# Sharing copies, squares and casts between ScalarE and VectorE, and taking each inverse square root as one GpSimd power

## The edit

Each step of the plan may now have a time on VectorE, one on ScalarE and one on GpSimd. The plan gives ScalarE the copies out of PSUM, the squares, and some casts, wide copies and row scalings, when ScalarE would be free long enough before its next exponential and VectorE is behind (`help_step`); otherwise VectorE does them. Each inverse square root becomes one power of -0.5 on GpSimd (`pool_step`, `root`), which waits for VectorE's step ahead of it and is waited for by the one behind it. The rows of a norm are scaled in one broadcast multiplication on VectorE, or tile by tile on ScalarE. The pacing constants of the plan differ: the feed-forward layer is rationed from 20 to 360 us of planned time in place of 60 to 260, and local attention is held back until all global groups have been chosen from chunk 1 on, not from chunk 2 on. The last addition of a chunk is turned round: the sum with the feed-forward part is made ahead of the local output, which is added last. Waits go through a class that leaves out those already known to hold.

```diff
 SCRATCH = 7 - sum(SETS)
 RING = 18
 LOCAL_BUFS = 2
-LATE_LOCAL = NC - 2
+LATE_LOCAL = NC - 3
 PV_COLS = 256
 
 PE_SEEN, ACT_SEEN, DVE_SEEN, POOL_SEEN, DMA_SEEN = 0.25, 0.2, 0.08, 0.12, 0.1
 MODE_SWITCH = {"qk": 0.107, "pv": 0.14, "full": 0.1}
-PATIENCE = 0.7
+PATIENCE = 0.3
+HELP_LATE, HELP_BUSY = -0.3, 0.3
+POW_FIXED, POW_EACH, POOL_CONSTANTS = 0.4, 0.01, 9.0
 F32_TURN, F16_TURN = 0.27, 0.06
-FFN_FROM, FFN_TO = 60.0, 260.0
-QK_RANK, PV_RANK = 1.25, 1.4
-BLOCK_PACE, KEYS_LEAD = 0.45, 30.0
+FFN_FROM, FFN_TO = 20.0, 360.0
+QK_RANK, PV_RANK = 1.25, 1.8
+BLOCK_PACE, KEYS_LEAD = 0.5, 40.0
 X_LOADED = (4.8, 5.6, 6.3, 7.0)
...
-    final = [("final", c) for c in range(NC)]
+    final = [("sum", c) for c in range(NC)]
...
+def act(n):
+    return 0.18 + n / 1200
+
+
+def by_tile(n):
+
+    return n * (act(P) + 0.09)
+
...
-def dve_ops(item):
...
+def power(n):
+    return POW_FIXED + POW_EACH * n
+
+
+def rope_steps(nt):
+    n = nt * (QC + KC)
+    small, q, k = 0.16 + n / 8 / 960, n * 4 // 5, n // 5
+    made = [(one(n), (), act(n)), (one(n), ()), (one(n), (SQUARES,)), (small, (REDUCE,)),
+            (None, (3,), None, power(n // 8)), (one(n // 2), ()), (one(n // 2), ()), (one(n), (1, 5, 6))]
+    return made + [(one(q), (ADD, ROOT)), (one(k), (ADD, ROOT)), (two(k), (K_NORMED,), act(k)),
+                   (two(q), (Q_NORMED,), act(q)), (one(k), (K_HIGH,)), (four(8 * 2 * k), (K_HIGH, K_LOW), act(8 * 2 * k)),
+                   (one(q), (Q_HIGH,)), (four(2 * q), (Q_HIGH, Q_LOW), act(2 * q))]
+
+
...
+    def help_step(self, t, wanted):
+
+        found, others = [], 0
+        for name in self.chains:
+            item, op = self.dve_next(name)
+            if item is None:
+                continue
+            mine = self.reader.get(item) == "ACT"
+            step = steps(item)[op]
+            others += 2 if mine else step[0] is not None and self.step_ready(item, op, "DVE") <= t
+            if self.reader.get(item, "ACT") == "ACT" and len(step) == 3 and self.step_ready(item, op, "ACT") <= t and t + step[2] <= wanted + HELP_LATE:
+                found.append((self.pressing(name, item, "ACT"), name, item, op))
+        if not found or (others < 2 and self.free["DVE"] <= t + HELP_BUSY):
+            return False
+        _, name, item, op = min(found, key=lambda x: x[0])
+        self.order["ACT"].append((item, op))
+        self.free["ACT"] = t + steps(item)[op][2]
+        self.step_made(name, item, op, self.free["ACT"] + ACT_SEEN)
+        if pe_parts(item):
+            self.reader[item] = "ACT"
+        return True
+
+    def pool_step(self, t):
+        found = []
+        for name in self.chains:
+            item, op = self.dve_next(name)
+            if item is not None and len(steps(item)[op]) == 4 and self.step_ready(item, op, "POOL") + POOL_SEEN <= t:
+                found.append((self.pressing(name, item, "POOL"), name, item, op))
+        if not found:
+            self.times += [self.step_ready(item, op, "POOL") + POOL_SEEN for item, op in map(self.dve_next, self.chains)
+                           if item is not None and len(steps(item)[op]) == 4]
+            return False
+        _, name, item, op = min(found, key=lambda x: x[0])
+        self.order["POOL"].append((item, op))
+        self.free["POOL"] = t + steps(item)[op][3]
+        self.step_made(name, item, op, self.free["POOL"] + POOL_SEEN)
+        self.free["POOL"] += POOL_CONSTANTS if len(self.order["POOL"]) == 1 else POOL_SEEN
+        return True
...
-                sp.wait_ge(dve_done, made("final", c))
+                sp.wait_ge(dve_done, made("wo", "local", c)[0])
...
+            def root(item, op):
+
+                kind, k, c = item
+                n = SIZES[c]
+                for signal, count in seen.before(item, op):
+                    pool.wait_ge(signal, count)
+                if kind == "norm" and k == "global":
+                    of = small[k][0][:, 0:2 * n].rearrange("p (a t) -> p a t", a=2)
+                    return nc.gpsimd.tensor_tensor(rs[:, :, chunk(c)], of,
+                                                   minus_half[:, 0:2 * n].rearrange("p (a t) -> p a t", a=2), ALU.pow)
+                n = n if kind == "norm" else n * (NH + NKV)
+                return nc.gpsimd.tensor_tensor(small[k][1][:, 0:n], small[k][0][:, 0:n], minus_half[:, 0:n], ALU.pow)
+
+            pool.wait_ge(consts_ready, 2)
+            root(*ORDER["POOL"][0]).then_inc(roots_done, 1)
...
+            pool.wait_ge(roots_done, 1)
             order(nc.gpsimd.memset(V["local"][:], 0.0))
             for i in range(2):
                 half = slice(KW * i, KW * (i + 1))
@@ -835,6 +1062,10 @@
                 if i < RG - 1:
                     order(last)
             last.then_inc(consts_ready, 1)
+            pool.wait_ge(consts_ready, 6)
+            for n, (item, op) in enumerate(ORDER["POOL"][1:], 1):
+                pool.wait_ge(roots_done, n)
+                root(item, op).then_inc(roots_done, 1)
 
         @block.scalar
...
+            def scaled(to, of, factors, n):
+                for t in range(n):
+                    last = nc.scalar.activation(to[:, t, :], of[:, t, :], ACT.Copy, scale=factors[:, t:t + 1])
+                return last
+
+            def shared(item, op):
+
+                kind = item[0]
+                if kind in COPIES:
+                    before_copy(act, seen, item, op)
+                    to, of = copied(item, op)
+                    return nc.scalar.copy(to, of)
+                if kind == "rope":
+                    _, k, c = item
+                    for signal, count in seen.before(item, op):
+                        act.wait_ge(signal, count)
+                    if op > SQUARES:
+                        to, of = copied(item, op)
+                        return nc.scalar.copy(to, of)
+                    for i in range(n_proj(c)):
+                        for signal, count in seen.step(("proj", k, c, i), 0):
+                            act.wait_ge(signal, count)
+                    flat = raw[k][:, 0:SIZES[c]].rearrange("p t n -> p (t n)")
+                    return nc.scalar.activation(squares_of(k, SIZES[c] * (QC + KC)), flat, ACT.Square)
+                if kind == "xn":
...
+                                           mv[:, chunk(c), 0:1].to_broadcast([P, n, D]), ALU.subtract)
+                return by_row(xr["global"][:, 0:n, :], xn[:, chunk(c), :], rs[:, 1, chunk(c)], n)
+
+            def by_row(to, of, factors, n):
+                wide = factors.rearrange("p (t a) -> p t a", a=1).to_broadcast([P, n, D])
+                return v.tensor_tensor(to, of, wide, ALU.mult)
...
-                if op < 3 + RSQRT:
-                    return rsqrt(op - 3, y, a, t, u)
-                wide = y.rearrange("p (t a) -> p t a", a=1).to_broadcast([P, n, D])
-                return v.tensor_tensor(xr["local"][:, 0:n, :], x1c, wide, ALU.mult)
+                return by_row(xr["local"][:, 0:n, :], x1c, y, n)
...
-            def rsqrt(i, b, a, t, u):
-
-                if i == 0:
-                    return v.tensor_scalar(t.bitcast(I32), a.bitcast(I32), 1, None, ALU.logical_shift_right)
-                if i == 1:
-                    return v.tensor_scalar(b.bitcast(I32), t.bitcast(I32), -1.0, float(0x5F3759DF), ALU.mult, ALU.add)
-                if i % 3 == 2:
-                    return v.tensor_tensor(t, b, b, ALU.mult)
-                if i % 3 == 0:
-                    return v.scalar_tensor_tensor(u, t, -0.5, a, ALU.mult, ALU.mult)
-                return v.scalar_tensor_tensor(b, u, 1.5, b, ALU.add, ALU.mult)
 
...
                         return v.tensor_tensor(x1[:, chunk(c), :], xn[:, chunk(c), :], b, ALU.add)
-                    dve.wait_ge(dve_done, made("wo", "global", c))
-                    return v.tensor_tensor(x1[:, chunk(c), :], x1[:, chunk(c), :], b, ALU.add)
-                if kind == "final":
+                    for signal, count in seen.item("sum", c):
+                        dve.wait_ge(signal, count)
+                    return v.tensor_tensor(x_sb[:, chunk(c), :], x_sb[:, chunk(c), :], b, ALU.add)
+                if kind == "sum":
                     c = item[1]
```

More of the change, by code:

```diff
@@ L244, in dve_ops @@
         n = SIZES[item[2]]
+        small = 0.17
         ops = [(0.29, ()) for _ in range(n)] + [(0.18, (i,)) for i in range(n)]
-        ops += [(0.17, tuple(range(n, 2 * n)))] * 2 + [(0.17, (2 * n, 2 * n + 1))]
-        ops += [(0.17, (2 * n + 1 + i,)) for i in range(1, RSQRT)]
-        return ops + [(0.36, (2 * n + 1 + RSQRT,)) for _ in range(n)]
+        ops += [(small, tuple(range(n, 2 * n)))] * 3 + [(None, (2 * n, 2 * n + 1), None, power(2 * n))]
+        ops += [(one(P * n), (2 * n + 2,), by_tile(n))]
+        return ops + [(one(P * n), (2 * n + 3, 2 * n + 4), by_tile(n))]
     if kind == "norm":
-        n = tokens(item[2])
-        return chained([one(n), one(n)] + [0.17] * (1 + RSQRT) + [one(n)])
+        n = SIZES[item[2]]
+        wide = one(P * n)
```

(147 more changed lines are left out.)

469 lines of the change are left out of this document (258 added, 211 removed).

## The computation

```python
def rmsnorm(x, w):
    return x * jax.lax.rsqrt(jnp.mean(x * x, axis=-1, keepdims=True) + EPS) * w

def qk_norm(x):
    return x * jax.lax.rsqrt(jnp.mean(x * x, axis=-1, keepdims=True) + EPS)
...
def global_latent_attn(x, wq, w_kv_down, w_k_up, w_v_up, wo):
    q = split_heads(x @ wq, H)
    latent = x @ w_kv_down
    k = split_heads(latent @ w_k_up, KVH)
    v = split_heads(latent @ w_v_up, KVH)
    q, k = (rope(q, BASE_G), rope(k, BASE_G))
    q, k = (qk_norm(q), qk_norm(k))
    ...
    return merge_heads(sdpa(q, k, v, causal)) @ wo

def local_gqa_attn(x, wq, wk, wv, wo):
    ...
    mask = (diff >= 0) & (diff < WIN)
    return merge_heads(sdpa(q, k, v, mask)) @ wo
...
def ffn(x, w_gate, w_up, w_down):
    gate = fp4_linear(x, w_gate)
    y = fp4_linear(x, w_up)
    h = jax.nn.silu(gate) * y
    return fp4_linear(h, w_down)

xn = _layernorm(x, axis=-1)
a = xn + global_latent_attn(rmsnorm(xn, norm1_w), ...)
a = a + local_gqa_attn(rmsnorm(a, norm2_w), ...)
out = x + a + ffn(xn)
```

## Baseline

| | before |
|---|---|
| time, median of 3 runs | 419.19 us (416.27 to 420.54) |
| profiled execution | 416.81 us, span 414.4 us |
| PE busy | 348.2 us (84%) |
| DVE busy | 311.5 us (75%) |
| ACT busy | 279.5 us (67%) |
| POOL busy | 9.7 us (2%) |
| mean granted TensorE clock | 0.938 |

### Its profile

The page is one execution under the profiler, slowest core; times in us unless marked ns, Lnnn a source line. Parts: engine busy times, 40 slices in busy tenths (PEclk is TensorE's granted clock), DMA queues, the critical chain, the costliest instruction groups (busy, mean ns, idle before and its releaser), DMA issues.

```text
span 414.4 us, 10576 instructions
## 1 busy us (share of the span) xinstructions
PE 348.2 (84%) x4430; PEld 177.9 (43%) x4430; DVE 311.5 (75%) x811; ACT 279.5 (67%) x248; POOL 9.7 (2%) x34
## 2 busy tenths in 40 slices
PE   0439948999989998989989999999999999966093
PEld 0324532544534543545434445544444543445062
DVE  4898889769899989886985575899793077287934
ACT  1018707989977796786997777888898999820030
POOL 7100000000000000000000000000000000000000
PEclk9999976999999998999999999999999999996556
DMA  7000000000000000000000000000000001000001
GB/s 201 10 0 2 3 1 0 4 2 2 2 2 0 2 3 0 2 4 0 3 2 0 2 2 2 2 2 2 2 0 3 2 2 28 3 2 25 0 2 51
DMA packets 6677, 3.89 MB, mean 9 GB/s; under 512 B 1062, under 2 KB 6502, under 8 KB 6630
## 3 DMA queue, kind: packets, MB, share of 16 engines
q1 hardware_dynamic: 5766, 2.73, 2.4%
q10 hardware_dynamic: 864, 0.49, 0.4%
HBM read 2.17 MB, written 1.05 MB: 8 GB/s over the span
## 4 chain that ended last, share of the span: by engine, by line
PE 47%; DVE 38%; issue 9%; ACT 3%; DMA 1%; DVEq 1%; ACTq 0%
PE o_acc L943 20%; PE scores L906 8%; ACT probs L855 3%; PE scratch L982 3%; PE scratch L1034 3%; PE scratch L1012 2%; DVE q_tmp L1106 2%; DVE q_tmp L1104 2%; DVE q_tmp L1098 2%; PE scratch L1049 2%; DVE qs L1090 2%; PE scratch L1000 2%; DVE o_sb L1272 1%; DVE q_tmp L1100 1%; PE scores L911 1%
## 5 line engine op out<-in xcount | busy, mean ns | idle before, releaser
L855 ACT ACTIVATE probs<-scores 128x1536 f32<-128x1536 f32 (+1 forms) x231 | 272.1, 1237 | 110.6 <-PE scores L906 41.9
L943 PE MATMUL o_acc<-probs,Vg 128*32 128x256 f32 (+1 forms) x2304 | 153.1, 380 | 1.3 <-ACT probs L855 0.8
L906 PE MATMUL scores<-QT_global,KT_g 32*128 32x512 f16 (+3 forms) x640 | 84.2, 362 | 5.1 <-ACT probs L855 4.3
L943 PEld LDWEIGHTS o_acc<-probs,Vg 128*32 128x32 f32 x2304 | 59.1, 110 | 57.5 <-issue 30.4
L906 PEld LDWEIGHTS scores<-QT_global,KT_g 32*128 32x128 f16 x640 | 20.8, 92 | 67.0 <-issue 33.2
L1034 PE MATMUL scratch<-wguT,xqT 128*128 128x352 f32 x64 | 24.3, 487 | 3.0 <-DVE h L1400 2.1
L1272 DVE STREAM_TRANSPOSE o_sb<-o_acc 128x512 f32<-128x512 f32 x16 | 11.4, 714 | 18.7 <-PE o_acc L943 18.4
L921 PE MATMUL scores<-eye,causal 32*128 32x128 f16 x256 | 18.1, 222 | 0.0
L1000 PE MATMUL scratch<-ident,k_wide_global 128*128 128x128 f16 x64 | 6.4, 266 | 13.8 <-DVE q_stack_global L1220 10.8
L1000 PE MATMUL scratch<-ident,k_wide_local 128*128 128x128 f16 x64 | 6.1, 243 | 11.5 <-DVE q_stack_local L1220 10.5
L1034 PEld LDWEIGHTS scratch<-wguT,xqT 128*128 128x128 f32 x64 | 10.2, 188 | 11.4 <-DVE h L1400 3.8
(11 more groups left out here) (160 smaller groups left out, 433.6 us busy)
## 6 DMA issues: line engine op xcount, KB each, us to landing
x_sb<-in_L_attn_hidden SPq DMA_DIRECT2D x4, 256.0 KB, 4.1
out<-x_sb SPq DMA_DIRECT2D x4, 256.0 KB, 2.3
rope_sb<-rope_tables ACTq DMA_DIRECT2D x1, 256.0 KB, 3.9
hq<-in_L_ffn_w_gate SPq DMA_DIRECT2D x1, 176.0 KB
hq<-in_L_ffn_w_up SPq DMA_DIRECT2D x1, 176.0 KB
wd_raw<-in_L_ffn_w_down SPq DMA_DIRECT2D x1, 176.0 KB, 5.2
l_wq_raw<-in_L_attn_l_wq ACTq DMA_DIRECT2D x1, 64.0 KB, 3.7
g_wq_raw<-in_L_attn_g_wq SPq DMA_DIRECT2D x1, 64.0 KB, 3.4
```

The lines of the kernel that those rows point to most:

```text
L855: nc.scalar.activation(probs[:, u["slot"]:u["slot"] + nb, 0:wide], scores[:, u["bank"]:u["bank"] + nb, 0:wide], ACT.Exp, scale=EXP_SCALE). ...
L906: mm = nc.tensor.matmul(scores[:, u["bank"] + i, p.col:p.col + size], KT["global"][rows, p.g, 0, p.k0:p.k0 + P], qt[:, p.lo:p.hi], start=j ...
L943: mm = nc.tensor.matmul(o_acc[RQ * i:RQ * (i + 1), lo:hi], v, probs[:, plan.slot_of[RG * n + i], at:at + hi - lo], start=q.first and part ...
```

## A guess before measuring

It took TensorE to bound 200 to 360 us and a dependent chain mostly through VectorE the start; 8 us from both paths, 5 at the end and 3 in the middle sum to 16, from 419 to 403 us, range 392 to 415.

## On the chip

New time over old: 1.134, so slower.

The changed kernel takes 473.58 us (median of 4 runs, 472.94 to 477.48) where the kernel before, with a fourth run, takes 418.58 us (416.27 to 420.54): a ratio of 1.134, 95% interval 1.125 to 1.142. It is 55 us slower. Runs more than 1.5% above the fastest of their kernel count as disturbed and are left out of ratios and differences; this concerns two runs, both of the last experiment.

What follows compares the result with a forecast made beforehand.

Steps and rivals of the forecast that it cites:

- the power's price: Each inverse root on GpSimd: no row priced the power; taken as about 1 us with its two handovers.
- Its own way to the other side: Power of some 4 us: both paths grow 3 us, late exponentials cost the middle 4, filler lost; about 427 us, chance 0.09.
- the first chunk's path: Dependent chain at the start, mostly VectorE, with one norm and one rotation: 2.5 us from roots, perhaps 1.5 from ScalarE's help.
- the last local chunk's path: Dependent chain at the end with one norm and one rotation: 2.5 us from roots, perhaps 1.5 from ScalarE's help.
- the forecast path: First chunk's or last local chunk's path with the short power, each gaining some 2.5 us from it.
- The start was to shorten: First chunk's path: some 2.5 us from the short power and perhaps 1.5 us from ScalarE's squares and copies.
- The middle was to gain: At 200 to 300 us a lighter VectorE recovers part of TensorE's gaps, 4.5 us of 100: 3 us.
- a shorter chain: Last local chunk's path at the end: some 2.5 us from the power, perhaps 1.5 us from ScalarE's squares and copies.
- a held-back local chunk: One more at the end fills TensorE's 17 idle us of 360 to 400 with work from the middle: 5 us.
- The rival that sharing and pacing cost: Experiments' theory B, whole kernel: ScalarE sharing and new pacing cost, so above 440 us with the multiplication; no chance given.

Runs made afterwards that it cites:

- the last experiment: The changed kernel with roots back on VectorE and ScalarE taking no copies, squares or casts: 407.06 and 412.52 us, 0.982 of the kernel before; two more runs not counted.

## Looking back

### Why the prediction was wrong

The forecast was 403 us, range 392 to 415, with 0.80 on faster. The kernel took 473.58 us, 1.134 of the kernel before.

**The main cause is the time of one instruction.** The power over 128x80 lasts 13.2 to 13.5 us on GpSimd, eight times in the kernel, and VectorE waits 76.3 us for those eight. With a multiplication put in the power's place, on the same engine, tiles and orders, which leaves the roots out, the kernel took 385.8 us. So the power costs 88 us, and without that cost the change is a gain.

**The step that failed is the power's price.** The prediction said that no row priced the power and took about 1 us for it, handovers included. The trace shows 1.07 and 2.01 us for the powers of the norms, but 13.2 to 13.5 us, thirteen times the estimate, for those of the rotations. Its own way to the other side was right in kind, a slow power on GpSimd that lengthens both dependent chains, but it allowed 4 us, put the outcome at 427 us and gave the slower side 0.09. The sum is loose as well: 3, 3 and 4 us on 419 are 429, and 3 us are what such a power adds to the forecast path, which had gained 2.5, not to the path as it was. An instruction that has not been timed needs a range as wide as what it might last, multiplied by its uses on the chain.

**The reach of the price was missed as well.** The prediction charged the power to the first chunk's path and the last local chunk's path alone. At the start, up to the first exponential, the power costs 11.9 us against the multiplication, and at the end, behind the last global weighted sum, 10.9. In the middle between them, which the prediction took to be bound by TensorE by its rows from 200 us on, it costs 68.6 us. One part of that is order: the engines' orders were fixed for a power of 1.2 us, and with the plan told 13.3 us instead, the powers just as long, the middle fell by 52 us and the kernel took 424.1 us. Another part is the clock: for the same 3929 matmuls of the middle TensorE was busy 318.6 us at a granted clock of 0.91, against 301.3 us at 1.00 with the short instruction. At the second power, for instance, TensorE did nothing from 65 to 70 us, and from 70 to 75 us its granted clock was 0.50, the 1.2 GHz level.

**The other terms were sized wrong too, in the other direction.** With the multiplication the gain over the kernel before is 31 us (416.8 to 385.8) where 16 were forecast for a short root:

- The start was to shorten by 4 us. The first exponential comes at 28.9 us instead of 29.5, so it gained 0.6. With the roots left on VectorE, and all else as changed, it comes at 32.0: there the rest of the change costs some 2.5 us, and the short instruction gives back 3.1.
- The middle was to gain 3 us. It went from 330.2 to 307.6 us: TensorE's standing still fell from 20.4 to 6.3 us (330.20 - 309.83 and 307.60 - 301.34), and its busy time by 8.5 us at a granted clock of 1.00 instead of 0.97. That is the term missed most, 22.6 us. The rows that were read for it began at 200 us, where TensorE stood still for 5.1 us up to 360. From 40 to 200 us it stood still for 14.3 us, at a granted clock of 0.90 to 0.98. With the roots left on VectorE the middle lasts 318.3 us, so roughly half of this gain needs no faster root.
- The end was to gain 4 us from a shorter chain and 5 from a held-back local chunk. It went from 54.7 to 46.7 us, but not by the chunk: behind the last global weighted sum stand the same six local weighted sums of 32 matmuls each as before, and 459 matmuls where there were 444. So no such work moved there.

With the roots left on VectorE, and all else as changed, the kernel took 402.5 us. That is the forecast of 403 us by luck: the forecast was for a short power on GpSimd, and with a short instruction there the kernel takes 385.8 us.

**The rival that sharing and pacing cost is refuted.** With the roots on VectorE and sharing and pacing as changed the kernel takes 0.963 of the time before (0.957 to 0.969). Taking ScalarE's share away as well gave 407.1 and 412.5 us in place of 402.5, so the sharing does not cost; how much it is worth stays open, since those two runs lie 5.5 us apart.

### What to carry to other kernels

An instruction count is no price: eleven VectorE instructions of 0.20 to 0.24 us were 2.6 us, and the one that replaced them took 13.2 to 13.5 us. Time a new operation at its real size before planning with it, and at two sizes, because here 4 columns cost 1.07 us and 80 cost 13.2. Where the order of every engine is fixed ahead, a duration set too low in the plan stops engines that have other work to do; setting it right brought back 49.5 us (473.6 to 424.1) while the power lasted as long as before.

### What the runs showed of the hardware

- On GpSimd a two-operand instruction over 128x80 float32 lasts 0.38 us as a multiplication (mean of the four for local attention; 0.73 for the global ones) and 13.2 to 13.5 us as a power: on one engine and one shape the operation makes the difference. The Trainium skill's "GPSIMD Engine Reference", section "Elementwise — side-by-side cycle accounting", gives 4497 ns for an addition over 2048 elements, which as an estimate is 2.2 ns an element and 0.18 us for 80, any fixed part spread over the elements. The local multiplications here, at 0.383 us for 80 columns and 0.262 us for 4, rise by 1.6 ns a column, of that order; the power, at about 160 ns a column, is not covered by the figure.
- GpSimd's long power was not seen to slow a VectorE instruction of two inputs beside it. The addition over 128x640 at 20.96 us, in the midst of a power, lasts 0.83 us; in the kernel with the multiplication the same one, with nothing on GpSimd, lasts 0.82. One multiplication of the weights' quantization, at 20.87 us in the kernel whose plan knew the power's time, took 0.84 us right behind the start of a power, but the next like it, beside the same power, took 0.69, against 0.68 with no power.
- TensorE's stops cost twice, as waiting and as a slower clock behind them. With the short instruction in the power's place TensorE stood still for 6.3 us of the middle, its granted clock was 1.00 throughout, and it needed 301.3 us for 3929 matmuls; with the powers it stood still for 57.6 us, the clock was 0.91 on average, and the same matmuls needed 318.6 us.
